# Softmax in cross attention divided after the value product, and token ranks computed one stage later

**Profiler page.** How to read it: one execution, slowest core, us unless ns; L and a number is a source line. 1 busy time by engine, 2 the same in 40 slices (tenths; PEclk the granted TensorE clock), 3 DMA queues, 4 the chain that set the end, 5 groups by cost and what they waited for, 6 DMA issues and landing times. The chain is left out here.

```text
span 1212.9 us, 32719 instructions
## 1 busy us (share of the span) xinstructions
PE 1096.6 (90%) x12588; PEld 952.4 (79%) x12588; DVE 752.6 (62%) x1462; ACT 544.5 (45%) x1073; POOL 432.3 (36%) x582
## 2 busy tenths in 40 slices
PE   4899999899989789889868887799979999998998
PEld 3799999799978656666645554699957999996998
DVE  4656545466648776887858996566625544554665
ACT  2565556332234235545536664233226556653231
POOL 3633433111134433243246776322234454331000
PEclk7999999999999899999999999899989999999999
DMA  6222322210011000000011110311112332221000
GB/s 234 46 44 50 80 43 43 72 49 5 5 28 35 10 2 3 3 2 3 1 37 37 49 53 36 110 55 51 36 44 54 79 69 61 52 58 21 18 26 26
DMA packets 56705, 52.40 MB, mean 43 GB/s; under 512 B 4552, under 2 KB 49168, under 8 KB 56528
## 3 DMA queue, kind: packets, MB, share of 16 engines
q1 hardware_dynamic: 54784, 47.21, 15.4%
q0 software_dynamic: 1632, 4.46, 1.2%
q10 hardware_dynamic: 240, 0.06, 0.0%
HBM read 26.28 MB, written 8.65 MB: 29 GB/s over the span
## 5 line engine op out<-in xcount | busy, mean ns | idle before, releaser
L513 POOL TENSOR_TENSOR p_e<-p_e,p_inverse 128x1024 f32<-128x1024 f32 x64 | 122.2, 1911 | 233.2 <-DVE p_inverse L509 233.1
L493 DVE TENSOR_REDUCE p_top<-psum 128x16 f32<-128x1024 f32 x64 | 77.9, 1217 | 126.6 <-PE psum L923 122.9
L452 PE MATMUL psum<-p_xh,w_h 128*128 128x256 f32 x528 | 151.2, 286 | 4.5 <-ACT p_keys L1018 1.7
L454 PE MATMUL psum<-p_xh,w_l 128*128 128x256 f32 x528 | 149.2, 282 | 0.0
L453 PE MATMUL psum<-p_xl,w_h 128*128 128x256 f32 x528 | 149.0, 282 | 0.0
L452 PEld LDWEIGHTS psum<-p_xh,w_h 128*128 128x128 f32 x528 | 100.9, 191 | 9.3 <-DVE p_xl L419 2.1
L534 ACT ACTIVATE p_pt<-psum 128x512 f32<-128x512 f32 x128 | 70.3, 594 | 79.2 <-PE psum L525 79.2
L452 PE MATMUL psum<-w_h,p_hid_h 128*128 128x256 f32 (+1 forms) x358 | 103.6, 289 | 0.3 <-DVE x L2401 0.3
L453 PEld LDWEIGHTS psum<-p_xl,w_h 128*128 128x128 f32 x528 | 100.9, 191 | 0.1
L454 PEld LDWEIGHTS psum<-p_xh,w_l 128*128 128x128 f32 x528 | 100.9, 191 | 0.0
L453 PE MATMUL psum<-w_l,p_hid_h 128*128 128x256 f32 (+1 forms) x358 | 100.9, 282 | 0.0
(11 more groups left out here) (238 smaller groups left out, 2989.7 us busy)
## 6 DMA issues: line engine op xcount, KB each, us to landing
p_vals<-p_staged SPq DMA_DIRECT2D x64, 256.0 KB, 4.7
w_raw<-in_w SPq DMA_DIRECT2D x24, 256.0 KB, 3.8
w_raw<-in_w SPq DMA_DIRECT2D x8, 536.0 KB, 3.7
w_raw<-in_w SPq DMA_DIRECT2D x8, 384.0 KB, 3.4
sorted_in<-x SPq DMA_DIRECT2D x17, 128.0 KB, 1.8
sorted_out<-x SPq DMA_DIRECT2D x17, 128.0 KB, 1.7
raw_w<-in_w SPq DMA_DIRECT2D x4, 512.0 KB, 7.0
out<-x SPq DMA_DIRECT2D x8, 256.0 KB, 2.1
```

The costliest lines, as they stand in the source:

```text
L452: pe.matmul(out, sh, mh, start=start, stop=False)
L454: return pe.matmul(out, sl, mh, start=False, stop=stop)
L493: dve.tensor_reduce(self.top[:, k, :], self.scores(k), AX.X, ALU.max).then_inc(self.top_done, 1)
L513: pool.tensor_tensor(self.e[:, k], self.e[:, k], wide(self.inverse[:, k, :], 2, SEQ), ALU.mult)\
```

**Old kernel.**

| what | value |
|---|---|
| median of 3 runs | 1214.0 us (1213.71 to 1215.76) |
| profiled execution, its own time / its span | 1214.77 us / 1212.9 us |
| mean granted TensorE clock | 0.977 of full speed |
| TensorE matmul busy | 1096.6 us, 90% |
| VectorE / ScalarE / GpSimd busy | 752.6 / 544.5 / 432.3 us |
| first to last score of cross attention | 628.2 to 734.9 us |
| sum over 1024 exponentials, VectorE | 1216 ns each |

**Reference program.**

```python
vm = expert_mask(token_type_ids)[..., None]
x = rms_norm(hidden_states, ln_in_w)
mixed = jnp.where(vm, x @ v_qkv, x @ l_qkv)
...
ci = rms_norm(hidden_states, ln_post_cross_w)
cq = heads(ci @ cq_w, NH, CHD)                 # 16 heads of 8
ckv = encoder_outputs @ ckv_w
ck, cv = jnp.split(ckv, 2, axis=-1)
ck, cv = (heads(ck, NH, CHD), heads(cv, NH, CHD))
cctx = sdpa(cq, ck, cv, causal=False)          # softmax(q k / sqrt(8)) @ v
cctx = cctx.transpose(0, 2, 1, 3).reshape(b, l, CC)
hidden_states = hidden_states + cctx @ cdense_w
```

**Change tried.** In cross attention the exponentials are no longer divided. TensorE multiplies them by the values and, with a matrix of ones per head (`per_head`), also forms their sums in the other half of the same bank; VectorE takes the reciprocal of the sums and multiplies the output by it. The output's low part goes to GpSimd, and so does the low part of the normalised rows; the weight split moves to the end of GpSimd's step, behind the scatter. The second exponential of a block moves on ScalarE from the end of its step to behind the next block's queries. Fewer `keep_clock` matmuls run. The ranks leave the setup: GpSimd makes their masks at the start of self attention, TensorE sums them there, and the rest runs in its tail.

```diff
+class Undivided(Softmax):
+    def divide_output(self, dve, t, k, job, n):
+        at = self.core.psum[:, self.ring.bank(job), :]
+        dve.wait_ge(self.ring.full_of(job), self.ring.filled(job, t))
+        dve.wait_ge(self.out_low, BT * t + k + 1)
+        dve.reciprocal(self.inv[:, k, :], at[:, n:2 * n]).then_inc(self.inv_done, 1)
+        dve.wait_ge(self.inv_done, BT * t + k + 1)
+        dve.tensor_tensor(self.out[:, k, :], at[:, 0:n], self.inv[:, k, :], ALU.mult).then_inc(self.ring.empty_of(job), 1)
+    def high(self, act, t, k, job, dst):
+        act.wait_ge(self.ring.empty_of(job), self.ring.drained(job, t))
+        act.activation(dst, self.out[:, k, :], ACT.Copy).then_inc(self.out_high, 1)
...
+    def low(self, pool, t, k, dst, high):
+        pool.wait_ge(self.out_high, BT * t + k + 1)
+        pool.tensor_tensor(dst, self.out[:, k, :], f32(high), ALU.subtract).then_inc(self.out_low, 1)
...
 def setup(core):
...
-            pe.wait_ge(types_set, 4)
-            for i, kind in enumerate((is_v, is_o)):
-                done = pe.matmul(core.psum[:, 5, i * P:(i + 1) * P], kind[:, :], ones[:, :], start=True, stop=True)
-            done.then_inc(summed, 1)
...
-            dve.wait_ge(summed, 1)
-            dve.tensor_copy(totals[:, :, :], core.psum[:, 5, 0:2 * P]).then_inc(total_kept, 1)
-            dve.wait_ge(summed, 2)
-            chained(dve.tensor_copy(count[:, :], core.psum[:, 6, 2 * TILES:2 * TILES + 1]))
...
-            dve.tensor_tensor(core.rank[:, :], rank_v[:, :], rank_o[:, :], ALU.add).then_inc(ranked, 1)
             for c in range(1, n_chunks):
                 part = slice(c * wc, (c + 1) * wc)
                 dve.wait_ge(w_high, c + 1)
                 dve.tensor_tensor(l[:, part], raw_w[:, part], f32(h[:, part]), ALU.subtract).then_inc(kept, 1)
...
 def self_attention(core, n):
...
             def head():                                    # GpSimd
                 norm.invert(pool, 0)
                 pool.memset(vals[:, :, :, :, :], 0.0).then_inc(cleared, 1)
+                set_types()
                 late(0)
...
                 for k in range(BT):                        # TensorE, head
                     project_qk(0, k)
-                keep_clock(pe, core, 7, 6)
+                sum_types()
+                keep_clock(pe, core, 6, 4)
...
             def tail():                                    # TensorE
                 pe.wait_ge(soft.less_done, BT * NB)
-                keep_clock(pe, core, 3, 14)
+                rank_types()
+                keep_clock(pe, core, 2, 10)
...
             def tail():                                    # VectorE
+                rank_rows()
                 for k in range(BT):
                     outputs(NB - 1, k)
...
 def cross_attention(core, n):
...
-    soft = Softmax(core, n, place, ring2, ["pt01", "pt11"])
+    soft = Undivided(core, n, place, ring2, ["pt01", "pt11"], P)
...
             def late(t):                                   # GpSimd
                 bring_context(t)
                 norm.invert(pool, t + 1)
-                following.split(pool, t, cleared)
+                if t:
+                    low_outputs(t - 1)
+                turned.low(pool, t + 1)
                 if t >= 2:
                     scatter(t - 2)
-                soft.divide(pool, t, 0)
-                soft.divide(pool, t, 1)
+                following.split(pool, t, cleared)
...
             scatter(NB - 2)
+            low_outputs(NB - 1)
             scatter(NB - 1)
...
+                for e in range(2):                         # TensorE, weigh
+                    for s in range(4):
+                        done = pe.matmul(psum[32 * s:32 * s + 32, ring2.bank(job), P:2 * P], per_head[:, e, :, :, :],
+                                         pt[:, k, 2 * s + e, :], start=e == 0, stop=e == 1)
                 done.then_inc(ring2.full_of(job), 1)
...
             def step(u):                                   # TensorE
                 pe.wait_ge(soft.less_done, BT * u - BT + 1)
-                keep_clock(pe, core, 0, 8)
+                keep_clock(pe, core, 0, 4)
                 project_queries(u)
-                keep_clock(pe, core, 1, 3)
+                keep_clock(pe, core, 1, 2)
...
-                keep_clock(pe, core, ring_x.bank("xt"), 4)
+                keep_clock(pe, core, ring_x.bank("xt"), 2)
...
             def tail():
                 pe.wait_ge(soft.less_done, BT * NB)
-                keep_clock(pe, core, 3, 8)
+                keep_clock(pe, core, 3, 2)
...
             def step(u):                                   # ScalarE
                 keep_queries(u)
+                soft.exp(act, u - 1, 1)
                 keep_probabilities(act, core, ring2, pt, u - 1, 0)
...
                 keep_values(copy, 0, u, 1)
-                soft.exp(act, u, 1)
                 spread_keys(u + 1)
...
             def step(u):                                   # VectorE
                 norm.stats(dve, u + 1)
                 soft.less_top(dve, u, 0)
                 soft.less_top(dve, u, 1)
                 outputs(u - 1, 0)
                 keep_values(copy, 1, u, 0)
-                soft.sums(dve, u, 0)
                 outputs(u - 1, 1)
                 keep_values(copy, 1, u, 1)
-                turned.low(dve, u + 1)
                 spread_keys(u + 1)
-                soft.sums(dve, u, 1)
                 residual(u - 1)
```

More of the change, by code:

```diff
@@ L514, in divide, with __init__, begin, low_ready @@
             .then_inc(self.ready, 1)
+class Undivided(Softmax):
+    def __init__(self, core, n, place, ring, read_job, head_cols, banks=(0, 2)):
+        super().__init__(core, n, place, ring, read_job, banks)
+        self.inv, self.out = (place(s, [P, BT, head_cols]) for s in ("inv", "out"))
+        self.ready = self.exp_done
+        self.inv_done = core.sem(f"s{n}_inv")
+        self.out_high = core.sem(f"s{n}_out_high")
+        self.out_low = core.sem(f"s{n}_out_low")
+    def divide_output(self, dve, t, k, job, n):
[8 more added lines that the diff above has]
+        act.activation(dst, self.out[:, k, :], ACT.Copy).then_inc(self.out_high, 1)
+    def begin(self, pool):
+        pool.sem_inc(self.out_low, BT)
+    def low_ready(self, t, k):
+        return BT + BT * t + k + 1
+    def low(self, pool, t, k, dst, high):
+        pool.wait_ge(self.out_high, BT * t + k + 1)
+        pool.tensor_tensor(dst, self.out[:, k, :], f32(high), ALU.subtract).then_inc(self.out_low, 1)
 def turn_probabilities(pe, core, soft, ring, t, k):
@@ L571, in setup @@
     onehot = place("onehot", [SEQ, P])
[L572 to L577, removed]
     tables_sb = place("tables", [P, NCOLS - KEPT])
@@ L587, in setup @@
     w_high, ctx_high, steps, rope_done = core.sem("w0_high"), core.sem("ctx_high"), core.sem("setup_steps"), core.sem("rope_done")
-    tanh_done, zeroed = core.sem("tanh_done"), core.sem("pad_zeroed")
+    tanh_done, zeroed, sel_done = core.sem("tanh_done"), core.sem("pad_zeroed"), core.sem("sel_done")
     mask_done, pool_low, blank = core.sem("mask_done"), core.sem("w0_pool_low"), core.sem("blank")
-    rows_made, types_set, summed, total_kept, ranked = (core.sem(s) for s in ("rows_made", "types_set", "summed", "total_kept", "ranked"))
     n_chunks = len(landed)
@@ L621, in _ @@
             pool.memset(core.not_vm[:, TILES:TILES + BT], 0.0).then_inc(zeroed, 1)
[L622 to L627, removed]
             pool.wait_ge(tables, 16 * 8)
@@ L703, in _ @@
             chained(dve.tensor_tensor(core.vm[:, 0:TILES], typef[:, 0, :], typef[:, 1, :], ALU.mult))
[L704 to L709, removed]
+            dve.tensor_scalar(core.not_vm[:, 0:TILES], core.vm[:, 0:TILES], -1.0, 1.0, ALU.mult, ALU.add).then_inc(sel_done, 1)
             for g in range(GROUPS):
@@ L1621, in self_attention @@
     tile = lambda k: slice(k * P, (k + 1) * P)
+    row_i, at_i = place("row_i", [P, P], I32), place("at_i", [P, 1], I32)
+    row, later, ones, is_v, is_o = (place(s, [P, P]) for s in ("row", "later", "ones", "is_v", "is_o"))
+    at_f, count, base, base_rows = (place(s, [P, 1]) for s in ("at_f", "count", "base", "base_rows"))
+    totals = place("totals", [P, 2, P])
+    thr, sel = (place(s, [P, SORTED]) for s in ("thr", "sel"))
+    rank_v, rank_o = (place(s, [P, TILES]) for s in ("rank_v", "rank_o"))
+    rows_made, types_set, summed, total_kept, ranked = (core.sem(s) for s in ("rows_made", "types_set", "summed", "total_kept", "ranked"))
     with nc.Block() as block:
@@ L1640, in late, with set_types @@
                 soft.divide(pool, t, 1)
+            def set_types():
+                pool.iota(row_i[:, :], [[1, P]], base=0, channel_multiplier=0).then_inc(rows_made, 1)
+                pool.iota(at_i[:, :], [[0, 1]], base=0, channel_multiplier=1).then_inc(rows_made, 1)
+                pool.memset(is_v[:, :], 0.0).then_inc(rows_made, 1)
+                pool.memset(is_o[:, :], 0.0).then_inc(rows_made, 1)
```

(79 more changed lines are left out.)

**Forecast.** The prediction took GpSimd's own loop, about 15.0 us a block, to bound steady blocks of cross attention. From 1214.0 us it took 4.3 for setup and 6.5 for cross attention, giving about 1203 us, range 1191 to 1210.

**Effect.** Run time went up by 1.3%.

The changed kernel takes 1231.3 us (median of 4 runs, 1228.06 to 1232.99) against 1214.9 us (1213.71 to 1218.31) for the kernel before: ratio 1.0126, 95% interval 1.0109 to 1.0143. It is slower by 16 us, where 1203 us was predicted.

A forecast was written before the change was run, and what follows sets the result against it.

The forecast's parts named there:

- GpSimd's new loop would bound the block: Cross attention: GpSimd's own loop takes about 15.0 us a block, against about 15.2 before; steady blocks gain 0.2 us each.
- Its scatters, split and copies: GpSimd's loop in cross attention: two scatters 2.4 us, split 2.5 us after a 1.1 us cast, context copies 0.7 us.
- The way from the norm inverse to the rows' high part: GpSimd's loop in cross attention: from the inverse's start to the end of the rows' high part, 6.6 us.
- the output's high and low parts: GpSimd's loop in cross attention: these parts follow the rows' high part and take 0.6 us, an estimate.
- the rows' low part at 1.5 us for 1.2: GpSimd's loop in cross attention: the rows' low part takes 1.2 us, estimated from the weight split.
- the rival: TensorE's granted clock falls, every block takes some 2 us more, about 1222 us; chance of slower 0.09.
- The first blocks: Cross attention: only the two intervals before the first scatter gain, 2.4 us each.
- the start of the stage: Start of cross attention: gains 1.4 us.
- The end of the stage: End of cross attention: loses 0.8 us, GpSimd's last low parts standing behind a split and a scatter.
- The setup and the ranks: Setup: without the rank chain, the weights' last three low parts on VectorE start 4.3 us earlier and the stage ends with them.
- the ranks fall into idle time: Self attention: the ranks should fall into idle time of VectorE and TensorE; no size given.

**Why the prediction was wrong.**

**The main cause.** The weight split was moved to the end of GpSimd's step in cross attention, behind the rows' low part. There it delays the next norm inverse, the first step of GpSimd's next turn, by 3.6 us, and every late block waits for that inverse. With the split alone moved back in front, all else as in the changed kernel, the kernel took 1207.7 us instead of 1231.3 us, and cross attention 131.6 us instead of 156.9 (141.9 before the change). The rest of the change in cross attention, the undivided exponentials included, is a gain: 131.6 us for 141.9, where the ranks moved alone leave 142.0. A lower TensorE clock, which came with the long waits and the fewer clock-keeping matmuls, is the second part of the loss: with those matmuls put back the kernel took 1224.6 us.

**That GpSimd's new loop would bound the block: right in kind, mis-sized. This is the step that failed.** The prediction summed this loop to about 15.0 us (its terms add up to 15.1), against 15.2 us a block before, and concluded that steady blocks would gain 0.2 us; late blocks took 18 to 19 us. Its scatters, split and copies measured as predicted (2.3, 3.6 and 0.7 us in the block from 673.18 to 692.14 us). Two other terms failed. The way from the norm inverse to the rows' high part was copied from the kernel before as 6.6 us and measured 8.7; the step from there through the output's high and low parts was put at 0.6 us, an estimate for which no row was given, and measured 2.2 (681.88 to 684.07). With the rows' low part at 1.5 us for 1.2, these make up the block of 19.0 us. Some 1.5 us of that excess are the loop itself: with the former clock-keeping matmuls and the clock at 1.00 the loop still took 16.6 us. The other 2.4 us came with the lower clock.

**The division's place in the loop was missed.** In ScalarE's program the scaling of the turned rows stands behind the output's high part, and that part now waits for the sums, a reciprocal and a product. With the clock at full speed (the run with the clock-keeping matmuls back) ScalarE stood still for 1.20 us in front of the output's high part until VectorE had divided, and inverse to the end of the rows' high part took 7.9 us (691.41 to 699.26), 1.2 more than the 6.6 copied. Inverse to low part was 8.5 us there (691.41 to 699.95), against 7.2 predicted. The reciprocal was never priced in the prediction: over 128 columns it takes 0.96 us, beside 0.29 us for the product of the same shape. From 16 columns in SBUF (253 ns, the kernel before) to 128 in PSUM (956 ns) that is about 6.3 ns a column. The Trainium skill's VectorE: DVE Perf Modes ("First, the fixed hardware budget") says that the reciprocal is an iterative divide with a repeat count of 8. The trace agrees in so far as the reciprocal takes 3.3 times as long as the product of the same shape; no run here shows the repeats.

**The lower clock was priced as the rival, but it is a consequence.** I named a fall of the granted clock, some 2 us a block and 1222 us, as the way to be slower. It did fall: in the block at 669 us it was 0.82, TensorE had waited 3.4 us for the turned probabilities, and the value product then took 1.08 us at the lower level (0.50, 1.2 GHz), for 0.65 us at 2.4 GHz. But that wait is itself made by the loop, since ScalarE's copies stand behind the late inverse (3.75 us idle). With the former clock-keeping matmuls the clock was 1.00 in the late blocks of the traced run, the shortest of four (1221.2 us), and these blocks were still 16.6 us; the median was 1224.6 us. With the split in front the clock was 1.00 in the late blocks without those matmuls. So the clock adds to the loop's loss, by 6.7 us between the medians, and does not cause it.

**The first blocks: right in kind, too large.** Two blocks before the first scatter were to gain 2.4 us each, and the start of the stage 1.4. Three blocks ran before the scatters told, in 13.2, 13.7 and 14.0 us between maxima (628.55, 641.73, 655.42, 669.45 us). The kernel before took 13.2, 15.2 and 16.1 us for the same three (629.45, 642.61, 657.76, 673.82 us), the last at a clock of 0.89. So they gained 3.5 us and not 4.8, none of it in the first; the start gained 0.3. Against these 3.8 us stand 14.3 us lost in the four late blocks and 4.5 at the end of the stage.

**The end of the stage.** Forecast as 0.8 us longer. From the last maximum to the next stage it took 29.7 us (746.18 to 775.92) for 25.3 before (736.22 to 761.48), 4.5 us longer, with the last block's low parts behind a split and scatters as described. The mean clock hardly differs, 0.81 over this end and 0.82 before. With the split in front the end took 23.7 us, at a clock of 0.91.

**The setup and the ranks.** The setup was to give 4.3 us and gave 3.5, since the three low parts that end it take 4.81 us for 3.49. The first of them now runs beside a low part on GpSimd and takes 2.54 us for 1.22, ending 1.08 us after GpSimd's. That the ranks fall into idle time was wrong: one comparison of 17 columns on VectorE, 0.23 us in the setup, takes 1.74 us at the end of self attention beside GpSimd's 1.90 us division (608.42 to 610.32 us; the comparison ends at 610.36), and the output's low part follows it. The Trainium skill's SBUF — State Buffer ("Who interferes with whom") says that VectorE and GpSimd share a port pair under an exclusive lock: where they contend, whoever issues first holds it for its whole instruction and the other is blocked. This trace agrees in both places: VectorE's instruction does not end before GpSimd's has. With the ranks moved alone the kernel took 1216.0 us against 1214.0, ratio 1.0014 (1.0000 to 1.0028). In its trace, of a run of 1213.4 us, the setup's 3.4 us are given back, 1.5 us in self attention and 2.1 us in the untouched memory gate, whose start ran at a clock of 0.77 for 1.00. What lowers that clock is open.

**What to carry to other kernels.**

When work moves to an engine that starts a chain and also ends it, write out that engine's loop: whatever stands behind its last step delays its next first step. Put the long independent work (here the split) right behind the step that others wait for, so that it runs while the chain goes round the other engines. A chain's length read from the old trace holds only if nothing new is put on it.

**What the hardware showed that was not expected.**

- A large and a small instruction of VectorE were both longer beside a GpSimd instruction: a subtraction of 1024 columns in the setup took 2.54 us for 1.22, and a comparison of 17 columns at the end of self attention 1.74 us for 0.23. Both ended after GpSimd's instruction. Work that starts earlier can land beside something that slows it.
- With seven fewer clock-keeping matmuls a step the late blocks ran at a clock of 1.00 when the split stood in front (13.7 us each), and at 0.82 to 0.91 when it stood behind and TensorE waited 3.40 us for the turned probabilities, as in the block at 669 us.
- Stages with untouched code ran at another clock. The memory gate, 315 us behind the setup, took 81.8 us in the one trace of the kernel before and 83.0 to 84.5 us in the five kernels with the shorter setup; that the setup is the reason is not shown. In the two with the split in front, the end of self attention, the same code as in the changed kernel, ran slower (stage 201.5 and 202.7 us for 198.8): with the split alone in front the clock was 0.50 from 610 to 617 us, where the changed kernel had 1.00. This hides part of their gain in cross attention.
